# Masks in pairs into two banks, transposing transfers ahead of a slot's loads, another order of additions at the end of the attention

**Profiler page.** One profiled execution on the slowest core, in us unless ns is written; L12 is line 12 of the kernel. 1 busy time (PEld: TensorE's weight loads), 2 busy tenths in 40 slices (PEclk: granted clock), 3 DMA queues, 4 the chain that ended last, 5 costly groups with the idle time before them and its releaser, 6 DMA issues.

```text
span 1443.4 us, 21793 instructions
## 1 busy us (share of the span) xinstructions
PE 1423.5 (99%) x7045; PEld 1181.1 (82%) x7060; DVE 908.8 (63%) x1658; ACT 784.7 (54%) x2017; POOL 486.8 (34%) x446
## 2 busy tenths in 40 slices
PE   8999999999999999999999999999999999999999
PEld 6888888888888888888888888888887877778776
DVE  7645534525546566667666766677668777787764
ACT  5554455434446576666666666666665433544321
POOL 3572344604342033233333333333324224113320
PEclk9999999999999999999999999999999999999999
DMA  7436434445653555445444445555431669435763
GB/s 258 172 117 212 161 148 173 160 150 190 218 189 119 193 165 169 146 143 172 143 163 127 166 137 164 163 171 167 143 96 67 209 206 270 160 111 189 231 199 102
DMA packets 135151, 239.60 MB, mean 166 GB/s; under 512 B 38784, under 2 KB 55168, under 8 KB 134528
## 3 DMA queue, kind: packets, MB, share of 16 engines
q1 hardware_dynamic: 133888, 232.95, 49.1%
q10 hardware_dynamic: 1152, 5.24, 0.9%
HBM read 157.42 MB, written 73.40 MB: 160 GB/s over the span
## 4 chain that ended last, share of the span: by engine, by line
PE 94%; DVE 3%; issue 1%; ACT 1%; DMA 1%; SPq 0%; ACTq 0%; another core or an unknown queue 0%; DVEq 0%
PE bank L74 27%; PE bank L76 27%; PE bank L75 27%; PE bank L885 8%; PE bank L897 4%; PE bank L1356 1%; PE bank L1369 1%; DMA pr_xf<-ctxT 1%; DVE ff_xf L236 1%; PE bank L1334 0%; PE bank L621 0%; DVE ff_ops L289 0%; DVE ff_hid L1286 0%; DVE ff_x_res L1301 0%; ACT ff_used_s L1226 0%
## 5 line engine op out<-in xcount | busy, mean ns | idle before, releaser
L760 POOL TENSOR_TENSOR at_wo_s<-at_wo_raw,at_wo_s 128x512 fp32r<-128x512 f32 x128 | 165.1, 1290 | 427.3 <-ACT at_wo_s L805 427.3
L788 ACT ACTIVATE at_e<-bank,at_negmax 128x128 f32<-128x128 f32 x512 | 181.6, 367 | 168.6 <-DVE at_negmax L839 168.5
L74 PE MATMUL bank<-at_wo_s,at_o 128*128 128x512 f32 x512 | 221.7, 433 | 0.3 <-DVE at_o L831 0.3
L76 PE MATMUL bank<-at_wo_s,at_o 128*128 128x512 f32 x512 | 201.9, 394 | 0.0
L75 PE MATMUL bank<-at_wo_s,at_o 128*128 128x512 f32 x512 | 200.4, 391 | 0.0
L347 DVE SCALAR_TENSOR_TENSOR pr_qo<-bank,pr_qo 128x512 f32<-128x512 f32 x120 | 82.6, 688 | 175.7 <-PE bank L76 96.8
L268 ACT ACTIVATE pr_qo<-bank 128x512 f32<-128x512 f32 x160 | 95.6, 598 | 172.3 <-PE bank L76 171.1
L74 PE MATMUL bank<-pr_odd,pr_wop 128*128 128x512 f32 x400 | 158.5, 396 | 0.2 <-ACT pr_qo L268 0.2
L76 PE MATMUL bank<-pr_odd,pr_wop 128*128 128x512 f32 x400 | 156.0, 390 | 0.0
L75 PE MATMUL bank<-pr_odd,pr_wop 128*128 128x512 f32 x400 | 155.8, 389 | 0.0
L831 DVE TENSOR_TENSOR at_o<-bank,at_o 128x512 fp32r<-128x512 f32 x128 | 88.5, 692 | 87.9 <-ACT at_o L779 87.9
(11 more groups left out here) (146 smaller groups left out, 3296.2 us busy)
## 6 DMA issues: line engine op xcount, KB each, us to landing
q_d<-pr_qo SPq DMA_DIRECT2D x64, 512.0 KB, 2.6
at_q<-q_d SPq DMA_DIRECT2D x64, 512.0 KB, 3.5
at_wo_raw<-wo SPq DMA_DIRECT2D x128, 256.0 KB, 2.6
pr_wraw<-w_pairs SPq DMA_DIRECT2D x40, 512.0 KB, 3.3
h_d<-ff_ho SPq DMA_DIRECT2D x28, 512.0 KB, 2.9
ff_hid<-h_d SPq DMA_DIRECT2D x56, 256.0 KB, 3.6
v_d<-pr_vo SPq DMA_DIRECT2D x32, 256.0 KB, 2.0
k_d<-pr_qo SPq DMA_DIRECT2D x16, 512.0 KB, 3.0
```

Of the source, the lines that this page charges most:

```text
L74: nc.tensor.matmul(out, sh, mh, start=start, stop=False, skip_group_check=read_between)
L76: return nc.tensor.matmul(out, sl, mh, start=False, stop=stop, skip_group_check=read_between)
L760: self.nc.gpsimd.tensor_tensor(to[:, 1], self.wo_raw[:, number % 2], to[:, 0], ALU.subtract).then_inc(self.wo_low, 1)
L788: last = self.nc.scalar.activation(self.e[:, i], self.s_ps[:, i * KEYS:(i + 1) * KEYS], ACT.Exp, bias=self.negmax[:, i:i + 1], accum_out=s ...
```

**Old kernel.**

| what | value |
|---|---|
| median of 3 runs | 1445.74 us (1445.51 to 1445.82) |
| profiled execution, its own time | 1445.16 us |
| its span in the trace | 1443.4 us |
| PE busy | 1423.5 us (99% of the span) |
| DVE busy | 908.8 us (63%) |
| ACT busy | 784.7 us (54%) |
| POOL busy | 486.8 us (34%) |

**Reference program.**

```python
x = x + xattn(layernorm(x), ctx, Wq, Wk, Wv, Wo)
xf = layernorm(x).reshape(2048, 512)
inter = xf @ c1_w.T @ c2_w.T                 # rank 16, 1792 columns
idx = argmax(inter.reshape(2048, 56, 32), axis=-1) + arange(0, 1792, 32)
h = relu(einsum('bkm,bm->bk', w1[idx], xf))  # one row of w1 for each block of 32
x = x + einsum('bk,bkm->bm', h, w2t[idx])
```

**Change tried.** A mask call makes two masks one after the other, into banks 4 and 7, in every second slot; semaphore counts follow. The transposing transfers are issued ahead of the loads of their slot, the last one in slot 9 rather than 10. Two waits of the tile projection and of the first scores count fewer pieces. In the last drain slot DVE's additions of `x1`, splits and weight rounding have another order, and ACT stores `x1` later in job 0. Comments that start with # are added to say where a part stands.

```diff
     # FeedForward
-    def m_bank(self):
-        return self.banks[4]
+    def m_bank(self, number):
+        return self.banks[4 if number % 2 == 0 else 7]
...
     # transpose_chosen (SP)
-        wait(sp, self.mask_done, NI * (T - 1))
+        wait(sp, self.mask_done, NI // 2 * (T - 1))
...
     # use (DVE)
-        dve.wait_ge(self.mask_done, number + 1)
+        dve.wait_ge(self.mask_done, number // 2 + 1)
...
     # project_t (PE)
-        pe.wait_ge(self.plain_low, 8 * (T // 2 + 1))
-        pe.wait_ge(self.xT_copied, 8 * (T // 2 + 1))
+        pe.wait_ge(self.plain_low, 8 * (T // 2) + 7 + T % 2)
+        pe.wait_ge(self.xT_copied, 8 * (T // 2) + 7 + T % 2)
...
     # score (PE)
         if m == 0:
             pe.wait_ge(self.c_low, 1 + 2 * FQ)
-            pe.wait_ge(self.t_split, 2 * (T // 2 + 1))
+            pe.wait_ge(self.t_split, T + 1)
+        if m == 1 and T % 2 == 0:
+            pe.wait_ge(self.t_split, T + 2)
...
-    def mask(self, pe, number):
+    def masks(self, pe, number):
         T, i = number // NI, number % NI
         if number == 0:
             pe.wait_ge(self.constants_done, 1)
+            pe.wait_ge(self.attend.o_low, self.attend.SLOTS)
...
         wait(pe, self.used_done, number)
...
-        self.nc.tensor.matmul(self.m_bank()[:], self.leader[:], self.chosenT[T % 2][:, i], start=True, stop=True
-                              ).then_inc(self.mask_done, 1)
+        for chunk in range(2):
+            last = self.nc.tensor.matmul(self.m_bank(number + chunk)[:], self.leader[:], self.chosenT[T % 2][:, i + chunk],
+                                         start=True, stop=True)
+        last.then_inc(self.mask_done, 1)
...
-        CHUNK_JOB, CHUNK_SLOT = [1, 3, 4, 5], [0, 2, 6, 10]
+        CHUNK_JOB, CHUNK_SLOT = [1, 3, 4, 5], [0, 2, 6, 9]
...
     # SP, in each slot of the down product
+                    if slot in CHUNK_SLOT:
+                        ff.transpose_chosen(sp, 2 * TC * p + TC + CHUNK_SLOT.index(slot))
                     if slot + 6 < NI:
                         ff.load_w2(sp, NI * p + slot + 6)
                     if slot + ff.H_RING + 2 < 2 * NI:
...
-                    if slot in CHUNK_SLOT:
-                        ff.transpose_chosen(sp, 2 * TC * p + TC + CHUNK_SLOT.index(slot))
...
     # ACT, in each job of the up product
                     ff.copy_p1(act, job)
-                    if job == 0:
-                        at.store_x1(act, NT - 1)
...
                     ff.copy_u3(act, job)
+                    if job == 0:
+                        at.store_x1(act, NT - 1)
...
     # DVE, slots of the attention's end; k == SLOTS + TB - 1 is the last one (j == 7)
                 if last_slot:
                     at.add_x1(dve, u // GROUPS - 1, 0)
+                if k == SLOTS + TB - 1:
+                    ff.low_sums(dve, 0, 2)
+                    ff.split_t(dve, 0)
+                    at.add_x1(dve, NT - 1, 1)
+                    ff.split_t(dve, 1)
+                    ff.low_w2(dve, 0)
...
-                if last_slot:
+                if last_slot and k < SLOTS:
                     at.add_x1(dve, u // GROUPS - 1, 1)
...
                     for which in DRAIN_SPLITS[j]:
-                        ff.low_sums(dve, 0, which)
-                    if j == 6:
-                        ff.low_w2(dve, 0)
-                        for tile in range(2):
-                            ff.split_t(dve, tile)
+                        if which != 2:
+                            ff.low_sums(dve, 0, which)
...
     # DVE, in each job of the up product
                         ff.choose(dve, *chosen[1])
-                        ff.choose(dve, *chosen[2])
+                        if job > 0:
+                            ff.choose(dve, *chosen[2])
...
                     ff.add_c22(dve, job)
+                    if job == 0:
+                        ff.choose(dve, *chosen[2])
...
     # PE, last job of the up product
                     if job == last:
-                        ff.mask(pe, 2 * NI * p)
+                        ff.masks(pe, 2 * NI * p)
                     ff.p5(pe, job)
                     if job < last:
                         ff.score(pe, *scores[2])
-                    else:
-                        ff.mask(pe, 2 * NI * p + 1)
                     ff.p7(pe, job)
                 ff.score(pe, *scores_of_job(last)[2])
                 ff.p4(pe, last)
-                ff.mask(pe, 2 * NI * p + 2)
+                ff.masks(pe, 2 * NI * p + 2)
                 ff.p3(pe, last)
...
     # PE, after the down product of a slot
-                    if slot + 3 < 2 * NI:
-                        ff.mask(pe, number + 3)
+                    if slot % 2 and slot + 3 < 2 * NI:
+                        ff.masks(pe, number + 3)
```

More of the change, by code:

```diff
@@ L1283, in use @@
         dve.wait_ge(self.h_loaded[number % self.H_RING], 16 * (number // self.H_RING + 1))
-        dve.wait_ge(self.mask_done, number + 1)
+        dve.wait_ge(self.mask_done, number // 2 + 1)
         hid = self.hid[:, number % self.H_RING]
-        self.nc.vector.scalar_tensor_tensor(hid, self.m_bank()[:], 0.0, hid, ALU.max, ALU.mult).then_inc(self.used_done, 1)
+        self.nc.vector.scalar_tensor_tensor(hid, self.m_bank(number)[:], 0.0, hid, ALU.max, ALU.mult).then_inc(self.used_done, 1)
     def low_used(self, dve, number):
```

**After the run.** New time over old: 0.9963, so close to no change.

The changed kernel takes 1441.0 us (median of 20 runs) where the kernel before takes 1446.0 us beside it: ratio 0.9963, 95% interval 0.9957 to 0.9969, so 4.5 to 6.2 us less. The profiled execution took 1440.71 us, with a span of 1439.0 us in place of 1443.4 us.

What follows compares the result with a forecast made beforehand. PE was taken to bound the kernel where the change acts. The terms 3.6 + 1.5 + 0.5 + 0.4 = 6.0 us, taken from 1445.7 us, gave 1439.7 us, between 1437.8 and 1442.3 us.

Steps and rivals of the forecast that it cites:

- Both waits for the transposed chunk go, 3.6 us: PE's largest wait, at the first mask of the second tile, once per pair of tiles: all 3.6 us go.
- 3.4 us earlier and with fewer loads ahead of it: Pair 0's last transposing transfer: issued when its blocks are ready, 1214.2 us, not 1217.6 us; more than the 2.04 us wait.
- The drain, 1.5 us net: Waits of 1.4 us for x1 and 0.6 us before the tile projection go; 0.5 us returns in job 0.
- Half of the 1.1 us wait for DVE's multiplication stays won: A mask's wait in the second tile, where DVE and ACT are late: 0.5 us of 1.1 us counted as gain.
- The masks in pairs, 0.4 us: Fewer disturbed weight loads over 28 pairs of masks save 0.4 us; no matmul is removed.
- The reading that a mask costs 0.23 us: From mask to mask 2.98 us pass for 13 matmuls, so a mask costs about as much as any other.
- The strongest way to the other side: Transfers delay hidden values and w2, about 1 us at each of eight; job 0 stalls: about 1449 us; slower 0.02.

**Why the prediction was nearly right, and where it missed.**

The main cause is the earlier transposing transfers. With them alone, masks one by one and the drain as before, the kernel took 1442.55 us where the kernel before took 1446.48 us (ratio 0.9970); PE's two waits for the transposed chunks, 2.04 and 1.56 us, were gone, no other wait had changed by more than 0.1 us, and the last matmul was 3.86 us earlier. The whole change makes it 4.08 us earlier, and 1441.0 us in place of 1446.0 us by the measured times (ratio 0.9963). The 0.9 us between the two is not a further gain: 0.4 us is what the two traces differ by ahead of the change, and the traced run of the kernel before (1445.16 us) lies 0.9 us under its median, that of the changed kernel (1440.71 us) 0.3 us under its own.

Part of what the transfers bring in the medians is the clock. With them alone none of 6 runs had a mean granted TensorE clock under 1.000, of the kernel before 7 of 22 beside it; among runs at full clock alone the gain is 3.2 us, not 3.9 us. The prediction has no term for this.

- **The time.** Forecast were 1439.7 us, 1437.8 to 1442.3 us, and faster by more than 0.2%. Measured were 1441.0 us; direction, range and size hold, 5.0 us of the 6.0 us that were summed up. That it came this close is in part luck: by the traces the last matmul is 4.08 us earlier, two thirds of the sum, and the rest of the 5.0 us stands in none of its terms.
- **Both waits for the transposed chunk go, 3.6 us: missed in pair 0.** The step that failed is "3.4 us earlier and with fewer loads ahead of it": the sum took it that an earlier issue lands as much earlier, and counted nothing for PE's own earlier arrival. The transfer was issued 5.2 us earlier, but eight loads had been put out since the transposing transfer before it, nearly as many as before (nine), and five of them within the last 2.4 us. Its issue took 5.69 us in place of 2.61 us, it took 8.3 us to land in place of 5.1 us, so it landed 2.0 us earlier, and PE, which came there 1.6 us earlier, still waited 1.64 us of 2.04 us. In pair 1, which loads no x there, the wait went entirely, 1.56 us. With the loads of x for tile 3 moved behind the transfer its issue took 3.86 us and the wait in pair 0 was gone as well. So loads ahead of the transfer, on the same queue, kept it late; whether by their order or by the bandwidth that they take, no run tells apart. The Trainium skill, page "DMA: Bandwidth & Descriptors", section "Queues, rings and completion order", says that on each of the DMA engines the descriptors of a ring are consumed in order; the runs fit that.
- **The parts are not additive in pair 0.** With the transfers alone that wait was 0, with the drain added 0.8 us, with pairs added 0.3 us, with both 1.64 us. What PE gained ahead of this place became, in part, wait for the DMA queue.
- **The drain, 1.5 us net: right in mechanism, its size not settled.** The waits of 1.4 and 0.6 us went, and PE began the first job 2.4 us earlier (as with the drain changed alone). But 1.5 us of it came back by slot 11 of pair 0, not 0.5 us: 0.77 us before the third score, which waits for a comparison that DVE reaches late, the rest in smaller delays. With the drain alone 0.9 us arrived at the end of the trace, while its three runs at full clock are 1.5 us under those of the kernel before.
- **Half of the 1.1 us wait for DVE's multiplication stays won: missed.** It went, and two slots before the end of pair 0 PE was 1.4 us further ahead than a slot before, but waits of 0.5 us for DVE and of 1.1 us at pair 1's first job (0.4 us before) gave it back. At that job PE had no more than it had won by slot 13 of pair 0 (1.54 and 1.42 us). Before the change the chain that ended last runs along DVE and ACT through most of the stretch ahead of this wait (1246.9 to 1271.2 us), which would explain that PE's own gain doesn't shorten it; no run tests this.
- **The masks in pairs, 0.4 us: more in the slots without scores, nothing in the sum.** The reading that a mask costs 0.23 us, as any matmul, is an average over the slot; a slot without a mask takes 2.72 us and one with a single mask 2.99 us, so that mask costs 0.27 us. Two slots with their masks in a pair take 5.90 us in place of 5.98 us, and PE gains 0.7 us in the last fourteen slots of pair 1. Over the kernel nothing of it shows: without the pairs the last matmul was as early as with them. That weight loads are the reason, as the prediction had it, no run shows.
- **The strongest way to the other side, loads held back by the transfers:** it did not come. No wait of PE for hidden values or rows of w2 stands in either trace; ACT waits 1.8 us for rows of w2 in pair 0 of the changed kernel, which it did not before, and the stall in job 0 is the 0.77 us above.

**What to carry to other kernels.**

An earlier place in the issue order is worth what the transfer lands earlier, not what it is issued earlier: look at which loads were put on the same queue in the few microseconds ahead of it, and move those that nobody needs soon. When a wait's end is set by the DMA queue, time won ahead of it turns into wait. Test the parts of a joint change alone: here one part made most of the gain, and the masks in pairs were a loss of 2.7 us without it, with the clock lowered in 10 of 11 runs. So look at the clock of every run before a median is trusted: the drain's gain is in the runs at full clock and not in its ratio.

**What the runs showed of the hardware.**

- SP's issue of one transposing transfer of a chunk (128 tokens by 1792 columns of 2 bytes) took 1.52 us in pair 1 of the changed kernel, 1.6 us after the last load ahead of it had been put out, and up to 6.38 us among the loads of pair 0; SP issues no load in that time. From issue to landing it took 4.3 to 8.8 us in the changed kernel.
- With the masks in pairs alone, PE stood idle for 1.94 us, went on for about 0.9 us at 0.23 us from matmul to matmul, and then ran about 3 us at 0.43 us, TensorE's lower level of 1.2 GHz (granted clock 0.50 from 1399 to 1400 us, 0.66 from 1397 to 1402 us); after the other wait, of 2.92 us, the lower level was there at once (0.50 from 1225 to 1226 us). The Trainium skill, page "TensorE: Matmul & The Clock Gate", Part 1, says that the throttled state is the default and "activity releases the throttle"; this trace agrees, in that the higher level came back while PE worked without a pause.
- In the traced runs of the kernel before and of the drain alone, waits of 2.04 and 2.01 us left the granted clock at 1.00. Other runs of the same kernels had a mean clock under 1.000, 12 of 33 and 8 of 11; no trace of such a run was kept. That there too the clock falls after these waits is argued from the counts alone: with one wait of 1.64 us left (the whole change) it was 4 of 20 runs, and where the waits for the chunks were at most 0.8 us, none of 22.
- One bf16 mask among fp32r matmuls lengthens a slot by 0.27 us (2.99 us in place of 2.72 us for the slots without a mask at the very end), two in a row cost 0.23 us each (5.90 us less two times 2.72 us).
